# A cross-attention kernel: another order of work in its first stage, and in the last batch the maxima of two heads taken by one VectorE operation

## The edit

In the first stage, batch 0's context is made high and low in quarters (before: halves), the second half's load waits for the weights, the small rows (bo, ln_g, ln_b) are loaded after it, the projected queries are split in two halves, the last of the four key pieces (fk) stands behind the first four maxima, the first pair's maxima go by key column first, and the bias is made later, at item gk 0. In the loop the query projection of batch 1 alone is moved from tiles 1 and 2 to tiles 9 and 10. From unit 29 on the maxima of both heads of a pair are written to two neighbouring banks and reduced by one DVE operation (items YY and RR); the ring of four banks is then two slots of two, and these tiles have a loop of their own. The diff, with most unchanged lines left out:

```diff
@@ -60,18 +60,31 @@
...
+BOTH_FROM = UNITS - GROUPS + 1
...
     for p in range(PAIRS):
-        items += [("Y", u, p, t, c, i) for t in range(QTILES) for c in range(WIDE) for i in range(2)]
+        if u >= BOTH_FROM:
+            items += [("YY", u, p, t, c) for t in range(QTILES) for c in range(WIDE)] + [("RR", u, p)]
+            continue
+        if (u, p) == (0, 0):
+            turns = [(t, c) for c in range(WIDE) for t in range(QTILES)]
+        else:
+            turns = [(t, c) for t in range(QTILES) for c in range(WIDE)]
+        items += [("Y", u, p, t, c, i) for t, c in turns for i in range(2)]
         items += [("R", u, p, 0), ("R", u, p, 1)]
...
 def is_last_maxima(it):
-    return it[0] == "R" and it[2:] == (PAIRS - 1, 1)
+    return it[0] == "R" and it[2:] == (PAIRS - 1, 1) or it[0] == "RR" and it[2] == PAIRS - 1
@@ -81,11 +94,13 @@
 SOON, MAXIMA_SOON, MAXIMA_LATER = 2 * KPIECES, 2, 4
+FIRST_KEYS = KPIECES - 1
 WARM_UP = 48
 GAPS = [(1, "extra", 1, 1), (1, 1, 1, 2)]
+BOTH_GAPS = [(1, "extra", 1), (1, 1)]
@@ -96,6 +111,10 @@
...
+LATE_QUERIES = 9
@@ -110,12 +129,14 @@
...
             maxima += period(u)
-        self.maxima, self.taken, self.owed = maxima, 0, {}
-        self.first = self.add([("pq", 0, m) for m in range(HALVES)] + [("fk", 0, j) for j in range(KPIECES)])
+        self.maxima, self.taken, self.owed, self.both_from = maxima, 0, {}, None
+        self.first = self.add([("pq", 0, m) for m in range(HALVES)] + [("fk", 0, j) for j in range(FIRST_KEYS)])
         later = ([("pk", 0, 0, j) for j in range(KPIECES)] + [("gk", 0, j) for j in range(KPIECES)]
...
         start = len(self.items)
+        self.take_maxima(QTILES)
+        self.add([("fk", 0, FIRST_KEYS)])
         for n, it in enumerate(later):
@@ -123,10 +144,12 @@
...
         for s in range(TILES):
-            for k, what in enumerate(GAPS[s % 2]):
+            if self.both_from is None and s % 2 == 0 and self.maxima[self.taken][1] >= BOTH_FROM:
+                self.both_from = s
+            for k, what in enumerate((GAPS if self.both_from is None else BOTH_GAPS)[s % 2]):
                 self.gaps[s, k] = self.extras(s) if what == "extra" else self.take_maxima(what)
-        self.wide_from = max([s for s in range(0, TILES, 2) if any(len(self.gaps[s + n, k]) for n in range(2)
+        self.wide_from = max([s for s in range(0, TILES, 2) if any(len(self.gaps.get((s + n, k), ())) for n in range(2)
                                                                    for k in range(len(GAPS[n])))]) + 2
@@ -134,6 +157,8 @@
...
+        self.bias_at = self.at["gk", 0, 0]
         self.dve_items = [n for n, it in enumerate(self.items) if it[0] not in BY_ACT]
@@ -145,13 +170,18 @@
...
         self.banks, self.waits = [], []
-        last = [None] * RING
+        last = [-1] * RING
         for n, it in enumerate(self.items):
-            bank = min(range(RING), key=lambda i: -1 if last[i] is None else last[i])
-            before = last[bank]
+            if it[0] in ("YY", "RR"):
+                bank = min(range(0, RING, 2), key=lambda i: max(last[i:i + 2]))
+                taken = [bank, bank + 1]
+            else:
+                bank = min(range(RING), key=lambda i: last[i])
+                taken = [bank]
             self.banks.append(bank)
-            self.waits.append(before)
-            last[bank] = n
+            self.waits.append(sorted({last[i] for i in taken if last[i] >= 0}))
+            for i in taken:
+                last[i] = n
@@ -162,6 +192,8 @@
...
         for it in self.maxima[self.taken:self.taken + count]:
+            if it[1] >= BOTH_FROM and self.both_from is None:
+                break
             items.append(it)
@@ -180,7 +212,9 @@
...
         if b < BATCHES - 1:
-            items += [of_batch(it, b + 1) for tile, it in PROJECT if tile in (at, at + 1)]
+            late = LATE_QUERIES - PROJECT[0][0] if b == 0 else 0
+            items += [of_batch(it, b + 1) for tile, it in PROJECT
+                      if tile + (late if it[0] == "pq" else 0) in (at, at + 1)]
         return self.add(items)
@@ -340,6 +374,10 @@
...
+        def banks_of(n):
+            first = SBANKS + plan.banks[n]
+            return psum[:, first:first + 2, :]
@@ -403,6 +441,9 @@
...
             for n in range(2):
+                if n:
+                    sp.wait_ge(weights_loaded, 16 * 2)
                 sp.dma_start(ctx_in[:, :, CTX_PARTS[n]], ctxT_in[0].rearrange("(h p) k -> p h k", p=P)[:, :, CTX_PARTS[n]]
@@ -421,6 +462,7 @@
...
             sp.wait_ge(first_q_high, HALVES)
+            sp.wait_ge(first_q_low, HALVES)
             store_first_q()
@@ -444,7 +486,7 @@
...
             load_v(0, 1)
-            sp.wait_ge(first_lo, 3)
+            sp.wait_ge(first_lo, 1 + KPIECES)
             load_ctx(1)
@@ -510,10 +552,11 @@
...
                                pattern=[[-1, P]], channel_multiplier=1).then_inc(ident_made, 1)
+            for g in range(1, GROUPS - 1):
+                pool.memset(keys[g][:, :, :].bitcast(F32), 1.0).then_inc(keys_ones[g], 1)
+            pool.wait_ge(first_ctx_loaded[1], 16)
             for t, v in ((bo_row, bo), (g_row, ln_g), (b_row, ln_b)):
                 pool.dma_start(t[:, :], v.partition_broadcast(P)).then_inc(rows_loaded, 16)
-            for g in range(1, GROUPS - 1):
-                pool.memset(keys[g][:, :, :].bitcast(F32), 1.0).then_inc(keys_ones[g], 1)
@@ -642,11 +685,11 @@
...
                                .unsqueeze(2).to_broadcast([P, GROUP, 4, HD]), ACT.Copy).then_inc(rows_hi, 1)
-            for n in range(2):
-                cols = CTX_PARTS[n]
-                act.wait_ge(first_ctx_loaded[n], 16)
+            def ctx_high(j):
+                cols = slice(KFIRST[j], KFIRST[j] + KWIDE[j])
+                act.wait_ge(first_ctx_loaded[j // 2], 16)
                 act.activation(ctxT[HI][:, :, cols], ctx_in[:, :, cols], ACT.Copy).then_inc(first_hi, 1)
-            act.wait_ge(columns_loaded, 16)
@@ -723,14 +766,21 @@
...
-            for n in plan.first:
-                if plan.items[n] == ("fk", 0, 0):
-                    act.wait_ge(wv_loaded, 16)
-                    act.activation(wparts[HI][:, 2, :, :], w_in[:, 2], ACT.Copy).then_inc(weights_hi, 1)
-                take_first(n)
+            ctx_high(0)
+            ctx_high(1)
+            act.wait_ge(columns_loaded, 16)
+            for m in range(HALVES):
+                take_first(plan.at["pq", 0, m])
+            take_first(plan.at["fk", 0, 0])
+            ctx_high(2)
+            take_first(plan.at["fk", 0, 1])
+            ctx_high(3)
+            take_first(plan.at["fk", 0, 2])
+            act.wait_ge(wv_loaded, 16)
+            act.activation(wparts[HI][:, 2, :, :], w_in[:, 2], ACT.Copy).then_inc(weights_hi, 1)
             for n in plan.ahead:
                 it = plan.items[n]
-                if it[0] == "gk" or it[:3] == ("pk", 0, 0):
+                if it[0] in ("fk", "gk") or it[:3] == ("pk", 0, 0):
                     take_first(n)
@@ -810,17 +860,20 @@
...
             dve.tensor_copy(bv_wide, bv_col[:, :].unsqueeze(2).to_broadcast([P, HALVES, P])).then_inc(bv_spread, 1)
-            for n in range(2):
-                cols = CTX_PARTS[n]
-                dve.wait_ge(first_hi, 2 + n)
+            def ctx_low(j):
+                cols = slice(KFIRST[j], KFIRST[j] + KWIDE[j])
+                dve.wait_ge(first_hi, 2 + j)
                 dve.tensor_tensor(ctxT[LO][:, :, cols], ctx_in[:, :, cols], ctxT[HI][:, :, cols].bitcast(F32),
                                   ALU.subtract).then_inc(first_lo, 1)
-            dve.wait_ge(act_took, took(plan.at["pq", 0, HALVES - 1]))
-            dve.tensor_tensor(q_whole0.bitcast(F32R), q_whole0, q_high0, ALU.subtract).then_inc(first_q_low, 1)
-            dve.wait_ge(weights_hi, 2)
-            dve.tensor_tensor(wparts[LO][:, 2, :, :], w_in[:, 2], wparts[HI][:, 2, :, :].bitcast(F32), ALU.subtract
-                              ).then_inc(weights_lo, 1)
-            for j in range(KPIECES):
+            def q_low(m):
+                cols = slice(m * QUERIES, (m + 1) * QUERIES)
+                dve.wait_ge(act_took, took(plan.at["pq", 0, m]))
+                dve.tensor_tensor(q_whole0[:, cols].bitcast(F32R), q_whole0[:, cols], q_high0[:, cols], ALU.subtract
+                                  ).then_inc(first_q_low, 1)
+            def keys_low(j):
                 n = plan.at["fk", 0, j]
@@ -831,11 +884,23 @@
...
                 made.then_inc(dve_took, 1)
-            dve.wait_ge(rows_loaded, 16 * 3)
-            dve.wait_ge(bv_timed, 1)
-            dve.tensor_tensor(bo_row[:, :], o_bank[:, 0:DIM], bo_row[:, :], ALU.add).then_inc(bias_made, 1)
-            dve.wait_ge(bias_made, 1)
-            dve.memset(o_bank, 0.0).then_inc(bank_cleared, 1)
+            def bias():
+                dve.wait_ge(rows_loaded, 16 * 3)
+                dve.wait_ge(bv_timed, 1)
```

(87 more changed lines are left out.)

## The program it belongs to

```python
q_ = (q @ Wq + bq).reshape(b, lq, N_HEAD, qh)
k_ = (k @ Wk + bk).reshape(b, lv, N_HEAD, qh)
v_ = (v @ Wv + bv).reshape(b, lv, N_HEAD, vh)
scores = jnp.einsum('bqhd,bkhd->bhqk', q_, k_) / np.sqrt(qh).astype(jnp.float32)
attn = jax.nn.softmax(scores, axis=-1)
out = jnp.einsum('bhqk,bkhd->bqhd', attn, v_).reshape(b, lq, V_DIM)
out = out @ Wo + bo
x = resid + out          # resid is the input x
return (x - mu) / jnp.sqrt(var + LN_EPS) * ln_g + ln_b
```

## Baseline

| what | before |
|---|---|
| time, median of 3 (range) | 1319.5 us (1317.76 to 1325.46) |
| profiled execution: its time, its span | 1320.16 us, 1318.2 us |
| PE busy | 1267.7 us (96%) |
| DVE busy | 1097.2 us (83%) |
| ACT busy | 982.5 us (75%) |
| POOL busy | 413.7 us (31%) |
| chain that ended last, by engine | PE 80%, DVE 11%, ACT 4%, issue 2%, DMA 2% |

### One profiled run, no edit

How to read it: one execution, slowest core, us unless ns; L and a number is a source line. 1 busy time by engine, 2 the same in 40 slices (tenths; PEclk the granted TensorE clock), 3 DMA queues, 4 the chain that set the end, 5 groups by cost and what they waited for, 6 DMA issues and landing times.

```text
span 1318.2 us, 22782 instructions
## 1 busy us (share of the span) xinstructions
PE 1267.7 (96%) x8596; PEld 601.3 (46%) x8596; DVE 1097.2 (83%) x1981; ACT 982.5 (75%) x1890; POOL 413.7 (31%) x345
## 2 busy tenths in 40 slices
PE   7969999999999999999999999999999999999996
PEld 6634454444544444444544445444444445434322
DVE  6758878898888988898788988889889988899933
ACT  4327878778787777877787787877878777887884
POOL 3572101714044330725018150453307251011200
PEclk8869999999999999999999999999999999999999
DMA  5565482833737246452737337372464517371000
GB/s 150 147 189 100 112 149 98 154 113 78 150 93 153 94 96 157 93 121 83 137 111 150 107 82 137 104 161 85 103 159 86 111 33 140 107 138 32 29 1 16
DMA packets 49333, 143.66 MB, mean 109 GB/s; under 512 B 13604, under 2 KB 16164, under 8 KB 49220
## 3 DMA queue, kind: packets, MB, share of 16 engines
q1 hardware_dynamic: 34248, 101.94, 34.5%
q0 software_dynamic: 14832, 40.27, 12.1%
q10 hardware_dynamic: 144, 0.00, 0.0%
HBM read 87.84 MB, written 53.35 MB: 107 GB/s over the span
## 4 chain that ended last, share of the span: by engine, by line
PE 80%; DVE 11%; ACT 4%; issue 2%; DMA 2%; POOL 1%; SPq 0%; DVEq 0%; ACTq 0%; POOLq 0%
PE psum L1081 26%; PE psum L1047 25%; DVE mx L845 8%; PE psum L957 8%; PE psum L988 6%; PE psum L1008 6%; PE psum L964 2%; ACT probs L747 2%; PE psum L978 2%; ACT probs L756 1%; PE psum L1015 1%; DMA ctx_in<-in_ctxT 1%; PE psum L1028 1%; DMA kparts<-whole 1%; PE psum L1022 1%
## 5 line engine op out<-in xcount | busy, mean ns | idle before, releaser
L845 DVE TENSOR_REDUCE mx<-psum 128x1 f32<-128x512 f32 x1536 | 973.0, 682 | 146.2 <-PE psum L957 145.5
L747 ACT ACTIVATE probs<-psum 128x512 f32<-128x512 f32 x1600 | 842.8, 600 | 207.2 <-PE psum L1047 206.7
L1047 PE MATMUL psum<-qrys,keys 50*128 50x512 f32 x1600 | 554.0, 439 | 17.0 <-ACT probs L747 16.8
L957 PE MATMUL psum<-keys,qrys 48*128 48x512 f32 x1536 | 539.0, 443 | 3.4 <-DVE mx L845 1.2
L1047 PEld LDWEIGHTS psum<-qrys,keys 50*128 50x128 f32 x1600 | 256.1, 182 | 436.0 <-ACT probs L747 400.8
L1081 PE MATMUL psum<-probs,vals 128*17 128x512 f32 (+1 forms) x3328 | 439.8, 600 | 3.2 <-ACT probs L756 1.2
L957 PEld LDWEIGHTS psum<-keys,qrys 48*128 48x128 f32 x1536 | 244.1, 187 | 23.3 <-DVE mx L845 8.6
L537 POOL TENSOR_TENSOR high<-whole,zero 128x1604 fp32r<-128x1604 f32 (+1 forms) x22 | 56.1, 2550 | 502.5 <-ACT whole L704 475.1
L1081 PEld LDWEIGHTS psum<-probs,vals 128*17 128x17 f32 (+1 forms) x3328 | 55.2, 95 | 135.2 <-issue 112.4
L566 POOL TENSOR_TENSOR rstd<-mv,eps 128x1 f32<-128x1 f32 x32 | 6.0, 187 | 294.8 <-DVE mv L894 294.7
L1008 PE MATMUL psum<-wparts,ctxT 128*128 128x256 f32 (+1 forms) x624 | 88.3, 289 | 3.7 <-DVE negT L876 3.7
(11 more groups left out here) (86 smaller groups left out, 644.6 us busy)
## 6 DMA issues: line engine op xcount, KB each, us to landing
keys<-kparts SPq DMA_DIRECT2D x62, 401.0 KB, 8.7
vunits<-v_stage SPq DMA_DIRECT2D x8, 1768.0 KB, 6.1
vals<-vunits SPq DMA_DIRECT2D x32, 442.0 KB, 4.9
keys<-kparts SPq DMA_DIRECT2D x62, 200.5 KB, 7.1
kparts<-high POOLq DMA_DIRECT2D x15, 802.0 KB, 8.0
kparts<-whole POOLq DMA_DIRECT2D x15, 802.0 KB, 10.2
ctx_in<-in_ctxT SPq DMA_DIRECT2D x7, 1604.0 KB, 6.6
qrys<-qparts SPq DMA_DIRECT2D x62, 128.0 KB, 8.8
```

Source lines behind the costliest of these rows:

```text
L747: act.activation(probs[0:rows, s % PBUFS, h * BANK:(h + 1) * BANK], s_bank[n % SBANKS][0:rows, :], ACT.Exp, scale=SCALE).then_inc(probs_re ...
L845: dve.tensor_reduce(mx[u % 2][:, i, p, t, c:c + 1], bank, AX.X, ALU.max).then_inc(dve_took, 1)
L957: mm = pe.matmul(bank, qrys[g][rows, p, t * P:(t + 1) * P], keys[g][rows, p, c * BANK:(c + 1) * BANK], start=True, stop=True)
L1047: pe.matmul(s_bank[n % SBANKS][0:w, :], keys[g][rows, p, kt * P:kt * P + w], qrys[g][rows, p, :], start=True, stop=True).then_inc(scores_r ...
```

## Forecast, written ahead of the run

It took the first tiles to be bound by one wait, not an engine's work, and in the last batch both DVE and TensorE to be full. Sum: 1319.5 - 11 (wait) - 5 (start) - 1 (maxima) = 1302.5 us, range 1296 to 1311.

## Timing with the edit

Change in run time: +1.1%.

The changed kernel took 1335.68 us (median of 4; 1333.21 to 1336.96), the kernel before 1319.36 us (median of 4; 1317.76 to 1325.46): a ratio of 1.011, 95% interval 1.0078 to 1.0143. It is slower by about 16 us. The profiled executions show the same: spans of 1334.9 and 1318.2 us.

A forecast was written before the change was run, and what follows sets the result against it.

The forecast's parts named there:

- cheaper maxima: Last batch: DVE looks full but TensorE is too, so maxima paired in one DVE operation give back only 1 us.
- 2.0 us in 100 of score matmuls waiting: Last batch, kernel before: score matmuls wait 2.0 us in all, taken as the sign that TensorE is full.
- The first wait: First tiles: ACT idles 11.91 us until a store from whole lands; 11 us of it counted as gained.
- the later place: Batch 1's query projection moved eight tiles on, some 24 us at about 3 us a tile, well behind the store's landing.
- The start: First stage: quarters, later loads and bias start maxima 4 us sooner; four maxima before the last key piece give another 1.
- The strongest way to end slower: Last batch: TensorE waits at double slots, starving ACT 0.5 us over 39 tiles; first wait moves; about 1330; slower 0.02.
- the third group's keys: Loaded after the same store, from 95.41, landing close to their turn; in the slower case the first wait moves onto them.

## Review

### Why the prediction was wrong

It forecast 1302.5 us, faster by 17; the kernel took 1335.7, slower by 16. The main cause is the new loop of the last batch, which the forecast took for a gain of 1 us and which cost 19.4; next comes a wait that was moved and not removed, 10.1 us.

**The main cause, in the last batch: the order of the new loop.** The prediction said that DVE looks full there, but TensorE too, so that cheaper maxima give back about 1 us. They cost 19.4 us (units 27 to 30: 160.3 us against 140.9). The step that failed is what it took for the limit, with the loop's new order put at nothing. What repeats there is neither DVE's work nor TensorE's, but a round between PE and ACT over three score banks: two tiles are 4.13 us of exponentials plus the gaps in which ACT has no score to work on. In the old loop the gaps are 0.31 and 0.53 us, and two tiles take 4.96. In the new one they are 0.77 twice, and two tiles take 5.67; over the new loop's 20 pairs of tiles that is 14 us. That the order does it, and not the paired operation, was shown with the new loop kept and single heads, banks and operations put back: the same 2.82 us a tile, 14.0 us lost in these units, 1332.5 us in all. With the old loop and no pairs the four units took 142.2.

Two things changed in that order. The old loop puts the product with the values of every second tile between the third and the fourth score, where PE would otherwise wait for an exponential; the new loop puts both products behind the fourth score. And two maxima matmuls, not one, stand between that score and the product: 0.67 us from score to product against 0.43. The second adds 0.24 us to a gap (0.77 against 0.53), so by estimate it may be as much as 0.48 of the 0.71 us that two tiles lose. How the loss divides between the two was not tested: no run has single maxima in the new loop with only one of them changed.

The rest of the 19.4 us was not taken apart. TensorE's clock in that execution has a part in it: with the same loop and only the queries of batch 1 projected sooner, the granted clock stayed at 1.00 in unit 27, which took 38.52 us and not 40.89, and the four units lost 15.7.

**Pairs cost time in other orders as well.** With the product moved back in front of the fourth score and the pairs kept, two tiles took 5.32 us and the four units 157.2; with the pairs spread evenly, 5.43 and 151.5. In the first of these a wait for DVE to free a slot and two matmuls stand between the last score and the product (0.81 us against 0.43), and this lengthens ACT's gap from 0.53 to 0.90. Whether two single maxima in that place would cost as much was not run. Some of the loss in these two runs lies in stretches with other work or a lower clock (0.57 from 1255 to 1260 us in the first), and was not taken apart.

**What the pair saves is small.** One operation on 1024 elements takes 1.18 us in a row (2.36 for two), two on 512 took 1.25 (12.51 for twenty): 0.07 us, not the 0.14 that the mean durations show (1223 ns against twice 682). And DVE's time was not what was short: in 10 us of unit 30 it worked 8.16 in the new loop and 9.47 in the old one, which went faster.

**The forecast read busy shares as a limit.** It took 2.0 us in 100 of score matmuls waiting for a sign that TensorE is full. The Trainium skill, "Perfetto Trace Analysis", section Identifying the Most-Contended Engine, says that matmul busy time is no good measure of how close a kernel is to its limit, as matmuls are pipelined. The trace agrees: in 10 us of unit 30 PE shows 9.78 us busy with 74 matmuls before (1246 to 1256) and 9.55 with 67 after (1257 to 1267). The waits stood in another row, the weight loads of the scores: the changed kernel's show 42.4 us of idle time for 117 from 1150 to 1250 us, but before it was 40.3 for 137, so even that row had to be read against ACT's gaps. The same page of the Trainium skill, section Optimization Strategy, says that the same gap repeating can mean that there isn't enough PSUM for the next tile; ACT's repeated 0.77 us with three score banks would fit, but no run here had more banks.

**The first wait was read rightly, what follows it was not.** Before, ACT waited 11.91 us for the store of the keys before it could copy the projected queries of batch 1 into the tile whole; the prediction counted 11 us of that as gained, and called the later place well behind the store's landing. So it was: that copy now waits 0.63 us. From the loop's first exponential to the end of unit 0 the changed kernel takes 42.8 us against 51.0, so 8.2 us were gained there and not 11. What the prediction put at nothing is the next user of the same tile: the first key projection of batch 1 stays at tile 16, and the queries' split and store, moved eight tiles on, now end after it. ACT waits 6.93 us for that store, TensorE's granted clock is 0.50, its lower level, from 135.4 to 145 us behind it, and unit 1 takes 49.26 us instead of 39.12. With the queries' projection at tile 6 in place of tile 9 and nothing else changed, unit 1 took 39.14 us and the kernel 1326.2 (the last batch still lost its time). In the changed kernel the store's last part was issued 1.5 us after the load of the next context and landed 15.5 us later; whether that load slowed it was not tested by itself.

**The start came near its forecast in that trace, by luck in part.** Forecast 5 us, measured 4.6 at the loop's first exponential (77.84 against 82.47). In the six other traces with the same first stage it starts between 76.1 and 87.5 us, 80.5 in the mean of all seven, and the latest of them had the lowest granted clock from 20 to 40 us (0.50, against 0.69 in the changed kernel's). The one trace of before had 0.84 from 60 to 80 us, where the changed kernel's had 1.00. So what the start gains at the same clock stays open.

**The strongest way to end slower was named, and priced close:** TensorE starves ACT in the last batch and the first wait moves on, about 1330 us. (Its own terms, 0.5 us on 39 tiles with only the start's 5 us gained, give 1334.) Its 0.5 us a tile were 0.35 in the steady stretch; it blamed the double slots, where the order alone suffices; and the wait moved to the store of the queries, not to the third group's keys. It was given 2 chances in 100, and should have had many more.

The sum by the trace: -12.8 (first stage) + 10.1 (unit 1) + 19.4 (last batch) = +16.7 us, as the spans have it. With both losses taken out, the first stage alone, with the queries at tile 6, took 1312.5 us, 0.9942 (0.9922 to 0.9962) of the time before on the same chip, 1321.6: 9.1 us less, where the forecast had 16 for the start and the first wait.

### What to carry to other kernels

Where two engines hand work to each other through few buffers, look for the gap that repeats on the one downstream and ask what the other does in it: a long piece of work belongs where its engine would wait for a buffer anyway, what stands just ahead of it delays the next hand-over, and a new order can cost more than a cheaper operation saves. Before a write into a shared buffer is moved, list all writers of that buffer and the store that each of them waits for; moving one may only hand the wait to the next. And rewriting a loop for one operation changes its order too: time the order alone first.

### What was not expected of the hardware

- TensorE's granted clock fell in the new loop as well: 0.57 from 1165 to 1173 us of the changed kernel (0.50, the lower level, from 1166 to 1172), after two maxima matmuls had waited 0.66 us for DVE at 1164.9; products with the values came 3.7 to 4.0 us apart there instead of 2.83. The run with the queries at tile 6 has the same loop and, at 1152.1, the same wait of 0.65 us, but a clock of 1.00 from 1150 to 1170; its unit 27 took 38.52 us instead of 40.89. So that wait alone doesn't decide it, and what does stays open.
- DVE operations that follow each other overlap a little: single maxima of 682 ns follow each other every 0.63 us (12.51 for twenty), pairs of 1223 ns every 1.18 us. Durations alone overstate what joining two operations saves.
